# Quantising both FFN tiles of a pair as one 128x1408 set, in a slot laid out in phases, with the down projections at its end

**Profile.** One profiled execution on the slowest core, in us unless ns is written; L12 is line 12 of the kernel. 1 busy time (PEld: TensorE's weight loads), 2 busy tenths in 40 slices (PEclk: granted clock), 3 DMA queues, 4 the chain that ended last, 5 costly groups with the idle time before them and its releaser, 6 DMA issues.

```text
span 1675.9 us, 29040 instructions
## 1 busy us (share of the span) xinstructions
PE 1358.2 (81%) x9586; PEld 985.8 (59%) x9586; DVE 1347.9 (80%) x3203; ACT 901.8 (54%) x1387; POOL 737.6 (44%) x707
## 2 busy tenths in 40 slices
PE   2457688898887988888888888888898898898865
PEld 1334466666665766665665665665665666665643
DVE  4464589888989898888979898898989888878765
ACT  2363555655564755656564665656564665654310
POOL 4654354454535454453545353453445354422220
PEclk7678799999999999999999999999999999999987
DMA  4110112212121212212121212213121212112112
GB/s 130 25 52 15 45 26 48 73 39 79 42 78 42 79 33 49 73 39 79 42 74 39 67 45 49 79 32 85 42 71 42 55 56 48 42 32 45 42 41 50
DMA packets 171453, 88.98 MB, mean 53 GB/s; under 512 B 152230, under 2 KB 154662, under 8 KB 171302
## 3 DMA queue, kind: packets, MB, share of 16 engines
q1 hardware_dynamic: 171302, 87.02, 20.8%
HBM read 36.67 MB, written 12.58 MB: 29 GB/s over the span
## 4 chain that ended last, share of the span: by engine, by line
issue 34%; POOL 27%; DVE 19%; PE 13%; ACT 4%; DMA 2%; POOLq 1%; DVEq 0%; SPq 0%; ACTq 0%
POOL ffn_v L415 5%; PE rows L649 5%; PE gu L649 5%; POOL rstd L431 3%; DVE hq L1092 3%; POOL vsum L496 3%; POOL vdiff L471 3%; POOL pair_v L390 2%; DVE ffn_r L943 2%; POOL hsum L487 2%; POOL grad L478 2%; POOL grad L467 2%; DVE ffn_r L956 2%; DVE ffn_r L952 1%; PE energy L649 1%
## 5 line engine op out<-in xcount | busy, mean ns | idle before, releaser
L649 PE MATMUL energy<-xnT,yT 128*128 128x512 f16 (+1 forms) x1152 | 242.6, 369 | 128.7 <-DVE prob L1048 116.9
L546 ACT ACTIVATE prob<-prob,negmax 128x768 f32<-128x768 f32 x96 | 90.0, 937 | 349.2 <-DVE prob L1048 349.1
L415 POOL TENSOR_TENSOR ffn_v<-gated,ffn_s 128x704 f32<-128x704 f32 x96 | 133.1, 1387 | 303.3 <-DVE ffn_s_lo L1083 303.3
L649 PEld LDWEIGHTS energy<-xnT,yT 128*128 128x128 f16 x1152 | 120.4, 108 | 244.2 <-DVE prob L1048 129.6
L554 ACT ACTIVATE gated<-gu,w_size 128x352 f32<-128x352 f32 x192 | 106.3, 554 | 241.0 <-PE gu L649 240.5
L649 PE MATMUL rows<-dT,stage 128*128 128x256 f16 x1728 | 212.9, 279 | 21.8 <-DMA stage<-hq 21.8
L649 PE MATMUL gu<-gT,xqT 128*128 128x352 f16 x1152 | 210.6, 320 | 22.0 <-DVE gated L1061 22.0
L649 PE MATMUL gu<-uT,xqT 128*128 128x352 f16 x1152 | 213.4, 324 | 0.0
L649 PE MATMUL rows<-vo,probT 128*128 128x256 f16 x1728 | 208.7, 276 | 0.0
L649 PEld LDWEIGHTS rows<-dT,stage 128*128 128x128 f16 x1728 | 173.5, 101 | 51.9 <-issue 24.0
L649 PEld LDWEIGHTS rows<-vo,probT 128*128 128x128 f16 x1728 | 171.5, 99 | 27.2 <-issue 0.3
(11 more groups left out here) (141 smaller groups left out, 2774.1 us busy)
## 6 DMA issues: line engine op xcount, KB each, us to landing
img<-in_x_dram SPq DMA_DIRECT2D x16, 1512.0 KB
out_dram<-res SPq DMA_DIRECT2D x48, 256.0 KB, 2.1
h<-in_txt_dram SPq DMA_DIRECT2D x32, 256.0 KB, 2.9
stage<-hq SPq DMA_TRANSPOSE x96, 3.7
w_in<-in_L_ffn_w_gate_dram SPq DMA_DIRECT2D x1, 704.0 KB
w_in<-in_L_ffn_w_up_dram SPq DMA_DIRECT2D x1, 704.0 KB
w_in<-in_L_ffn_w_down_dram SPq DMA_DIRECT2D x1, 704.0 KB
img<-in_x_dram SPq DMA_DIRECT2D x32, 9.0 KB
```

The lines of the kernel that those rows point to most:

```text
L415: nc.gpsimd.tensor_tensor(mixed(ffn_v[:, t]), mixed(gated[:, t]), over_mixed(ffn_s[:, t, 3]), ALU.mult)\
L546: nc.scalar.activation(prob[:, t, :], prob[:, t, :], ACT.Exp, bias=negmax[:, t:t + 1], scale=-1.0, accum_out=rowsum[:, t:t + 1]).then_inc( ...
L649: return nc.tensor.matmul(o, l, r, start=first, stop=last, skip_group_check=True)
```

**Starting point.**

| what | value |
| --- | --- |
| median of 3 runs | 1678.86 us |
| the profiled execution | 1677.73 us, its span 1675.9 us |
| TensorE (PE) busy | 1358.2 us, 81% of the span |
| VectorE (DVE) busy | 1347.9 us, 80% |
| ScalarE (ACT) busy | 901.8 us, 54% |
| GpSimd (POOL) busy | 737.6 us, 44% |
| DMA, queue of the data | 20.8% of 16 engines' span |
| mean granted TensorE clock | 0.921 of full speed |

**Computes.**

```python
def fp4_quant_dequant(x):                      # blocks of 16 along the last dim
    scale = max(max(abs(xb)) / 6, 1e-12)
    q = _GRID[searchsorted(_MID, abs(xb / scale))] * sign(xb) * scale
def fp4_linear(x, w):
    return einsum('bsk,nk->bsn', fp4_quant_dequant(x), fp4_quant_dequant(w))

G = sum over 3 channels of hypot(sobel_x(x), sobel_y(x))         # (16, 256, 256)
h = concatenate([G, txt], axis=1)                                # (16, 768, 256)
n = layernorm(h)
h = h + softmax(4 * (n @ Wq) @ (n @ Wk).T) @ (n @ Wv) @ Wo
n = layernorm(h)
h = h + fp4_linear(silu(fp4_linear(n, w_gate)) * fp4_linear(n, w_up), w_down)
```

**Modification.** Both tiles of a pair are quantised as one set: one block maximum, one scale, one multiplication on GpSimd and one run of the five rounding operations on 128x1408 elements, in the slot after gate and up. The scale that rounds down by a hair is used throughout, which drops one operation, and a constant `w_unit` makes up for it. `gate(J-3, 0, 0)` and `gate(J-3, 0, 1)` stand earlier in VectorE's order, the second row maximum of the attention stands ahead of the rounding, and both down projections stand at the end of TensorE's slot, with the second tile's `finish` in the following slot. Both transposes and the store follow that order. GpSimd no longer waits for the quantised values. The core of the diff (what is left out are declarations, the same reordering in waits, and the weights' use of the helpers):

```diff
-                if there(J, -4):
-                    bo, _ = batch_of(b, j, -4)
-                    q = (j - 4) % PAIRS
-                    sp.wait_ge(down_taken, 2 * (J - 4) + 2)
+                if there(J, -5):
+                    bo, _ = batch_of(b, j, -5)
+                    q = (j - 5) % PAIRS
+                    sp.wait_ge(down_taken, 2 * (J - 5) + 2)
                     dst = out[bo][0:IMG_TOKENS].rearrange("(p r) d -> p r d", p=P) if q == 0 else \
                         out[bo][IMG_TOKENS:S].rearrange("(p r) d -> p r d", p=P)[:, 2 * q - 2:2 * q, :]
                     sp.dma_start(dst, res[:, q]).then_inc(out_stored[q], 16)
+                if there(J, -4):
+                    turn_hq(J - 4, 0)
+                    turn_hq(J - 4, 1)
...
-            def ffn_arg_of(f, t):
-                pool.wait_ge(ffn_scaled, 2 * f + t + 1)
-                nc.gpsimd.tensor_tensor(mixed(ffn_v[:, t]), mixed(gated[:, t]), over_mixed(ffn_s[:, t, 3]), ALU.mult)\
+            def ffn_arg_of(f):
+                pool.wait_ge(ffn_scaled, f + 1)
+                nc.gpsimd.tensor_tensor(mixed(ffn_v[:]), mixed(gated[:]), over_mixed(ffn_s[:, 3]), ALU.mult)\
                     .then_inc(ffn_arg, 1)
...
-                if there(J, -4):
-                    ffn_arg_of(J - 4, 1)
-                if there(J, -1):
-                    pool.wait_ge(ln2_var, J - 1 + 1)
-                    if there(J, -2):
-                        pool.wait_ge(pair_ready, J - 1)
-                    scale_shift(moments2, spread_eps2, rstd2, shift2, ln2_rstd)
...
+                if there(J, -4):
+                    ffn_arg_of(J - 4)
+                if there(J, -1):
+                    pool.wait_ge(ln2_var, J - 1 + 1)
+                    if there(J, -2):
+                        pool.wait_ge(pair_ready, J - 1)
+                    scale_shift(moments2, spread_eps2, rstd2, shift2, ln2_rstd)
...
-                    times_blocks(pair_v[:], pair_r[:, 2], pair_s[:, 1]).then_inc(pair_quantised, 1)
+                    times_blocks(pair_v[:], pair_r[:, 0], pair_s[:, 2]).then_inc(pair_quantised, 1)
...
-                if there(J, -3):
-                    ffn_arg_of(J - 3, 0)
-                    pool.wait_ge(ffn_quantised, 4 * (J - 3) + 2)
...
-                    if a == 0 and (not isinstance(f, int) or f > 0):
-                        act.wait_ge(ffn_arg, 2 * (f - 1) + t + 1)
-                    nc.scalar.activation(gated[:, t, a * HALF:(a + 1) * HALF], gu[:, 0, 0:HALF], ACT.Silu,
-                                         scale=w_size[:, 2, 0:1]).then_inc(silu_ready, 1)
+                    if t + a == 0 and (not isinstance(f, int) or f > 0):
+                        act.wait_ge(ffn_arg, f)
+                    at = t * INNER + a * HALF
+                    nc.scalar.activation(gated[:, at:at + HALF], gu[:, 0, 0:HALF], ACT.Silu,
+                                         scale=w_unit[:, 0:1]).then_inc(silu_ready, 1)
...
-                if there(J, -4):
-                    if there(J, -1):
-                        pe.wait_ge(attn_taken, 2 * (J - 1) + 1)
-                    else:
-                        pe.wait_ge(down_taken, 2 * (J - 5) + 1)
-                    down(J - 4, 0, 0)
...
-                if there(J, -4):
-                    if there(J, 3):
-                        pe.wait_ge(y_lo, J + 3 + 1)
-                    elif there(J, -1):
-                        pe.wait_ge(attn_taken, 2 * (J - 1) + 2)
-                    else:
-                        pe.wait_ge(down_taken, 2 * (J - 5) + 2)
-                    down(J - 4, 1, 1)
...
                 if there(J, 0):
                     turn_prob(1)
                 if there(J, -3):
@@ -897,13 +881,27 @@
...
                     attend(J, par, 0, 0)
+                if there(J, -4):
+                    if there(J, 3):
+                        pe.wait_ge(y_lo, J + 3 + 1)
+                    elif there(J, -1):
+                        pe.wait_ge(attn_taken, 2 * (J - 1) + 2)
+                    else:
+                        pe.wait_ge(down_taken, 2 * (J - 5) + 1)
+                    down(J - 4, 0, 1)
                 if there(J, -3):
                     gate_up(1, 1)
+                if there(J, -4):
+                    if there(J, 0):
+                        pe.wait_ge(attn_taken, 2 * J + 1)
+                    else:
+                        pe.wait_ge(down_taken, 2 * (J - 5) + 2)
+                    down(J - 4, 1, 0)
...
-                tick(nc.vector.tensor_scalar(s[:, 1], s[:, 0], 1.0 / GRID_MAX, SCALE_MIN, ALU.mult, ALU.max))
                 return down
...
+                    tick(nc.vector.tensor_scalar(w_unit[:, n:n + 1], w_size[:, 2 + n, 0:1], 1.0 / TIE_DOWN, None,
+                                                 ALU.mult))
...
-                    g = gated[:, t, a * HALF:(a + 1) * HALF]
-                    nc.vector.scalar_tensor_tensor(g, gu[:, 1, 0:HALF], w_size[:, 3, 0:1], g, ALU.mult, ALU.mult)\
+                    at = t * INNER + a * HALF
+                    g = gated[:, at:at + HALF]
+                    nc.vector.scalar_tensor_tensor(g, gu[:, 1, 0:HALF], w_unit[:, 1:2], g, ALU.mult, ALU.mult)\
                         .then_inc(gated_ready, 1)
...
-                def hidden_max(f, t):
-                    dve.wait_ge(gated_ready, 4 * f + 2 * t + 2)
-                    return block_max(unmixed(gated[:, t]), ffn_s[:, t, 0].rearrange("p (m n) -> p m n", n=MIX))
-
-                def hidden_scales(f, t):
-
-                    s = ffn_s[:, t]
-                    down = block_scales(s, hidden_max(f, t))
-                    ready = step_now()
-                    settle(down)
-                    tick(nc.vector.reciprocal(s[:, 3], s[:, 2]))
-                    settle(ready)
-                    largest = tick(nc.vector.tensor_reduce(row_s[:, t, 0:1], s[:, 1], AX.X, ALU.max))
+                def hidden_scales(f):
+
+                    dve.wait_ge(gated_ready, 4 * f + 4)
+                    largest = block_max(unmixed(gated[:]), ffn_s[:, 0].rearrange("p (m n) -> p m n", n=MIX))
+                    mark = block_scales(ffn_s, largest)
+                    settle(mark)
+                    nc.vector.reciprocal(ffn_s[:, 3], ffn_s[:, 2]).then_inc(ffn_scaled, 1)
+                    return mark
+
+                s_rows = ffn_s[:, 2].rearrange("p (t n) -> p t n", t=2)
+
+                def row_scales(largest):
+
+                    s = s_rows
                     settle(largest)
-                    inverse = tick(nc.vector.reciprocal(row_s[:, t, 1:2], row_s[:, t, 0:1]))
-                    tick(nc.vector.tensor_tensor(down_s[:, t:t + 1], row_s[:, t, 0:1], w_size[:, 4, 0:1], ALU.mult))
+                    inverse = tick(nc.vector.reciprocal(row_s[:, 1], row_s[:, 0]))
+                    tick(nc.vector.tensor_scalar(down_s[:], row_s[:, 0], w_unit[:, 2:3], None, ALU.mult))
                     settle(inverse)
-                    high = tick(nc.vector.tensor_scalar(ffn_s_hi[:, t], s[:, 1], row_s[:, t, 1:2], None, ALU.mult))
+                    unit = tick(nc.vector.tensor_tensor(ffn_s[:, 1].rearrange("p (t n) -> p t n", t=2), s,
+                                                        row_s[:, 1].unsqueeze(2).broadcast_to([P, 2, FBLK]),
+                                                        ALU.mult))
+                    settle(unit)
+                    high = tick(nc.vector.tensor_copy(ffn_s_hi[:], ffn_s[:, 1]))
                     settle(high)
-                    nc.vector.scalar_tensor_tensor(ffn_s_lo[:, t], s[:, 1], row_s[:, t, 1:2], ffn_s_hi[:, t],
-                                                   ALU.mult, ALU.subtract).then_inc(ffn_scaled, 1)
+                    return tick(nc.vector.tensor_tensor(ffn_s_lo[:], ffn_s[:, 1], ffn_s_hi[:], ALU.subtract))
 
                 def products(f, t, mark):
 
                     if not isinstance(f, int) or f > 0:
                         dve.wait_ge(hq_turned[t], 16 * f)
                     settle(mark)
-                    for part, s in enumerate((ffn_s_hi[:, t], ffn_s_lo[:, t])):
-                        nc.vector.tensor_tensor(mixed(hq[:, t, part, 0:INNER]), mixed(ffn_r[:, 2]), over_mixed(s),
-                                                ALU.mult).then_inc(ffn_quantised, 1)
+                    for part, s in enumerate((ffn_s_hi, ffn_s_lo)):
+                        nc.vector.tensor_tensor(mixed(hq[:, t, part, 0:INNER]),
+                                                mixed(ffn_r[:, 0, t * INNER:(t + 1) * INNER]),
+                                                over_mixed(s[:, t * FBLK:(t + 1) * FBLK]), ALU.mult)\
+                            .then_inc(ffn_quantised, 1)
...
-                    q = (j - 4) % PAIRS
-                    bf, fp = batch_of(b, j, -4)
+                    q = (j - (4 if t == 0 else 5)) % PAIRS
+                    bf, fp = batch_of(b, j, -4 if t == 0 else -5)
                     dve.wait_ge(down_ready, 2 * f + t + 1)
...
 
                 if old:
```

(130 more changed lines are left out.)

**After the run.** Run time went up by 7.3%.

The changed kernel took 1799.65 us (median of 4 runs, 1793.4 to 1802.54) against 1676.15 us before in the same comparison: a ratio of 1.0731, 95% interval 1.0692 to 1.077. It is 7% slower; the forecast was 1605 us with 1685 us as the upper end.

A forecast was written before the change was run, and what follows sets the result against it. Bound: a ring of waits through VectorE and TensorE, set by VectorE's order. 4.8 us a slot removed, less 3 to 3.5 us idle at the early gate, nets 1.5 us, 72 us over 48 slots: 1605 us, range 1545 to 1685.

The forecast's parts named there:

- ring of waits: Each slot as a loop of waits through VectorE and TensorE, neither saturated, with VectorE's order setting it.
- 4.8 us spared around VectorE: Per slot, VectorE's removed scale, small, rounding, maximum and reciprocal work plus its vanished wait for GpSimd: 4.8 us together.
- 3 to 3.5 us for the early gate: VectorE idle per slot at the first gate, now only about 2 us of rounding behind the second row maximum.
- the new places of the down projections: On TensorE: work unchanged, no cost named; one leaving the stretch before the first gate makes VectorE's wait there somewhat less.
- 1.5 us left to gain: Net gain per slot after VectorE's wait at the first gate; 72 us over 48 slots.
- TensorE's idle time as room: TensorE's work is unchanged, and its idle time of 29 in 200 us leaves room for the net gain.
- 4.0 us a slot less work on VectorE: Per slot: one scale operation 1.42 us, small ones 1.2, five roundings about 1.1, maximum and reciprocal about 0.3.
- 0.8 us less waiting for GpSimd: VectorE's wait for GpSimd's product before rounding, 37.6 us over 48 slots, vanishes as the second row maximum fills it.
- The other side: Early gate wait and serial maximum, scale and product cost 6 us a slot, not 3.3: 1735 us; chance of slower 0.15.

**Why the prediction was wrong.**

**The main cause.** The change cost 7.3% because its new order lengthened the slot's ring of waits in two places, each worth 83 to 95 us of 1800. With the down projections and their finishes put back into the middle of the slot alone (one slot later, as their input needs), the changed kernel took 1705.1 us; with the first gate moved behind the rounding and the products alone, 1710.5 us; with both, 1622.3 us, 3.1% faster than the kernel before (interval 2.9 to 3.4%). That kernel still quantises 128x1408 elements at once, so the joint quantisation wasn't the cost.

**The sum in its own terms.** The prediction added, per slot, 4.8 us spared around VectorE, took off 3 to 3.5 us for the early gate, put the new places of the down projections at no cost, and had 1.5 us left to gain. The runs, over the same 48 slots, show 1.1 us gained by the work spared and the rest of the order (52.0 us), 1.7 to 1.9 us lost by the gate (82.8 to 89.1 us), and 1.8 to 2.0 us lost by the down projections (88.3 to 94.6 us): 2.6 us lost. The move that was put at nothing was a loss, the gain was taken at over four times its worth, and the gate's price, the one loss that was named, was too high.

**The step that failed: TensorE's idle time as room.** The prediction said that TensorE's work was unchanged and its 29 idle us in 200 left room for the gain, and that a down projection leaving the middle of the slot would even shorten the way to the first gate. That way is mostly not TensorE's: from the second row maximum to the gate it runs through the exponential, four copies, the normalisation, a table load (1.28 us) and the silu on ScalarE. In the slot of the kernel before where it took 6.3 us, the down projection had ended at 862.89 us, before that maximum did (863.45 us), so there was nothing to shorten; in a slot of the changed kernel the way took 5.9 us. The down projection had been work that TensorE did while ScalarE's chain kept it waiting anyway. Taken out, it left TensorE waiting for the copy of the pair (102.6 us between 400 and 1500 us, where it had been 32.6) and for the first tile's probabilities (43.9 us, new), in each case the place where a projection had stood, and put at the end, where one took 1.96 us from its start to that of the work behind it, it delayed the last gate and up projection by its own length. In the kernel before, with its quantisation and gates as they were, the same move alone cost 51.3 us. There TensorE's wait for the row maximum (96.7 us) went at the same time, which may be why the loss is smaller than in the changed kernel; that wasn't tested.

**The early gate: seen, but costed in the wrong place.** The prediction named a wait of 3 to 3.5 us a slot at the first gate; three slots showed 3.94, 4.90 and 4.08 us, more than named, and still the kernel's time lost only 1.7 to 1.9 us a slot by it. It set this against the work that VectorE was spared, as if both were terms of one sum on one engine. What the wait held up counted, not VectorE's time: the pair's scale, then GpSimd's layernorm scale, then ScalarE, which stood 78.6 us in 32 slots of that stretch for it and came late with the second tile's probabilities, for which TensorE stood 46.4 us. With ScalarE alone reordered, so that nothing urgent stood behind that normalisation, 59.4 us came back although VectorE still waited 346.3 us at its gates over the span (348.9 in the changed kernel). And in the kernel of 1622.3 us, 3.1% faster than the one before, that wait was still 286.9 us, where the kernel before has 89.8: VectorE's idle time was not the price. About 30 us of the gate's 89 us weren't traced; that VectorE's lateness for later gates costs them is an argument, not a result.

**The work removed: right in sum, partly by luck, and of little weight.** Forecast were 4.0 us a slot less work on VectorE and 0.8 us less waiting for GpSimd; measured were 4.7 us (227.2 us in 48 slots) and 0.8 us (37.6 us gone). Inside the sum terms were off that cancelled: the scale operation fell by 2.6 us a slot, not by 1.4, since the one that stayed took 0.207 us and no longer 1.419, and the four products fell by 0.6 us that the sum didn't have; the five rounding operations fell by 0.8 and not 1.1 us, and the scaling of `down_s` took 0.2 us more. But a shorter list of instructions on an engine makes a ring shorter only where that engine is what the others wait for. Before, TensorE had waited 96.7 us for VectorE's row maximum between 400 and 1500 us; after the change it had no such wait left, and nearly all its waits (192.9 us) were for ScalarE. With the order mended, VectorE had 216.6 us less to do than before, and 52.0 us of that were collected.

**The other side, as the prediction put it.** It gave the way to a slower kernel as 1.2 us a slot and 1735 us, by the early gate and the serial maximum, scale and product over both tiles. The gate was in it; the down projections, the other half of the loss, were not.

**What to carry to other kernels.**

An engine's idle time need not be a reserve: ask of each instruction that is to be moved which other engine's chain it runs under now, and what will wait there once it is gone. An in-order engine that is made to wait early passes its lateness on to everything behind in its list, so follow those results through the other engines before pricing the wait. When a change both removes work and reorders it, run the two apart: here the change with its two costly moves undone or put off was worth 3%, and the moves cost over 10%.

**What the hardware showed beyond that.**

A VectorE operation on 128x44 elements lasted until GpSimd's operation beside it ended. Timeline of the kernel before, GpSimd and VectorE:

```profile
873.30 3.46 POOL L467 TENSOR_TENSOR grad<-grad 128x1536 f32<-128x1536 f32 x1
...
875.16 1.65 DVE L934 TENSOR_SCALAR ffn_s<-ffn_s 128x44 f32<-128x44 f32 x1
...
883.50 3.44 POOL L496 TENSOR_TENSOR vsum<-img 128x1536 f32<-128x1536 f32 x1 [3.94 <-DVE hq L1092]
...
883.79 0.89 DVE L929 TENSOR_REDUCE ffn_s<-gated 128x44 f32<-128x704 f32 x1
...
884.72 2.27 DVE L934 TENSOR_SCALAR ffn_s<-ffn_s 128x44 f32<-128x44 f32 x1
```

Both scale operations end when GpSimd's does (876.81 and 876.76; 886.99 and 886.94), while the block maximum beside it took its usual 0.89 us. In the changed kernel, where GpSimd had finished ahead of it in two slots in a row, the mean was 0.207 us on twice the elements. In the kernel before the next operation (L936), of the same kind and shape, took 0.175 us; by that, about 119 of the 136.3 us were holding and not work (an estimate, 96 times 1.419 less 0.175 us), over half of what VectorE lost. Part of it came back elsewhere: in the changed kernel the scaling of `down_s`, two elements a partition, took 0.80 us at 840.88 us and ended 0.03 us behind a GpSimd product, and took 0.21 us in the next slot. The Trainium skill, page "GPSIMD Engine Reference", section Specifications, says that GpSimd shares its SBUF interfaces with VectorE and contends with VectorE's instructions in a 2-port mode or with two SBUF inputs; the trace agrees that the two contend, with the ends 0.05 us apart, but doesn't show the mode of this one-input operation.

TensorE's clock fell after a long wait. Windows of the kernel after (length, busy and instructions by engine, granted clock, DMA); TensorE's wait of 3.20 us for the pair's copy ended at 844.93:

```profile
841.00:845.00 4.00, 0.80 (x8) 0.56 (x6) 3.86 (x9) 1.62 (x4) 1.88 (x5) 1.00 0.14 52
845.00:847.00 2.00, 1.91 (x11) 1.12 (x12) 0.27 (x1) 2.00 (x5) 0.00 (x0) 0.88 0.00 0
847.00:849.00 2.00, 2.00 (x10) 1.11 (x8) 0.00 (x0) 1.97 (x3) 0.00 (x0) 0.50 0.00 0
849.00:851.00 2.00, 2.00 (x16) 1.62 (x15) 1.76 (x3) 0.56 (x2) 0.00 (x0) 0.77 0.00 0
851.00:855.00 4.00, 4.00 (x32) 2.87 (x29) 3.97 (x9) 2.48 (x5) 0.00 (x0) 1.00 0.34 67
```

The clock went to 0.50, the level of 1.2 GHz, while TensorE was at work again, and six matmuls of the up projection took 1.97 us, where six took 1.06 us at 1.00 in the same slot later:

```profile
846.54 1.97 PE L647 MATMUL gu<-uT,xqT 128*128 128x352 f16 x6
...
853.49 1.06 PE L647 MATMUL gu<-uT,xqT 128*128 128x352 f16 x6
```

In the kernel before, the wait in this place at 865.04 us was 2.15 us and the clock stayed at 1.00; but it fell there too, after TensorE had waited 3.38 us for a row maximum: from 889 to 891 us it was 0.50, and twelve matmuls of the energy took 3.51 us instead of 2.12. The Trainium skill, page "TensorE: Matmul & The Clock Gate", section on the HAM clock gate, says that TensorE's clock has two levels, half and full, and that activity releases the throttle; 0.50 and 1.00 are what these windows show, the values between are what a window that holds both would give, and the clock was back at 1.00 from 851 us on, with TensorE at work since 844.93. Over 400 to 1400 us the mean granted clock was 0.94 against 0.95 before. For the same 9586 matmuls TensorE was busy 30.7 us longer than before (1388.9 against 1358.2 us), a quarter of the 125.1 us; in the kernel that took 1622.3 us it was busy 1342.2 us. How much of this is the clock, and how much of it reached the end, wasn't separated.
